# A graph attention kernel: one sorted tile in 64 is stored row by row from SyncE's queue

## The edit

The loop body is lengthened from 8 to 32 units. In units 0 and 16 of each 32 the last of the four tiles (a "single", 50 in all) is left out of GpSimd's scatters. For it VectorE makes the byte offsets (place x 13 x 32), and SyncE copies the tile into a buffer of its own (held), writes the offsets to DRAM and reads them back as one row, loads 16 of them at a time into registers, and stores 16 rows of 416 bytes with each of the 8 pairs that follow, one DMA a row. ScalarE's copy into recs[0] waits for one scatter less and for the copy into held. The windows' numbers are read 16 at a time in place of one for each pair. The end of the sort also waits for all rows. The branch for ScalarE (BY_ACT) is there with 0 rows.

```diff
...
@@ -76,6 +77,19 @@
 AHEAD = RB + 2
 RANK_OF = [NB - 1, NB - 2, NB - 3, *range(NB - 3)]
 NPS = NU // PU
+
+BODY = 32
+APART = BODY // 2
+SINGLE = (0, APART)
+N_SINGLE = 2 * (NCH // BODY)
+BY_ACT, BY_SP = 0, 128
+ACT_ROWS = 8
+SP_ROWS = 16
+STAGE, FETCH, SP_FROM = 6, 7, 8
+ACT_FROM = 9
+ROW_BYTES = ROW * 4
+assert NCH % BODY == NU and APART % NU == 0 and BY_ACT + BY_SP == P
+assert BY_ACT // ACT_ROWS <= APART and BY_SP // SP_ROWS <= APART // PU
 assert SMAX + SX + P <= CE and WP * WG == NCH and NCH % NU == 0 and WG % PU == 0 and NB % (2 * XG) == 0 and NT % 32 == 0
 
 
@@ -543,6 +557,12 @@
 
         recs = [sb(f"recs{c}", [P, CT, REC + DH]) for c in range(NU)]
         qk = [sb(f"qk{i}", [P, CT, DH]) for i in range(NS)]
+        held = [sb(f"held{i}", [P, ROW]) for i in range(2)]
+        thirteen = sb("thirteen", [P, 1], I32)
+        offset = [sb(f"offset{i}", [P, 1], I32) for i in range(2)]
+        offset_row = [sb(f"offset_row{i}", [1, P], I32) for i in range(2)]
+        offset_dram = nc.dram_tensor("offset_dram", (2, P), I32, kind="Internal").ap()
+        rec_bytes = rec_dram.rearrange("r f -> (r f)").unsqueeze(0).bitcast(U8)
 
         def pb(name, shape):
             return ctx.enter_context(nc.psum_tensor(name, shape, F32))
@@ -573,35 +593,70 @@
         units_sent = sem("units_sent")
         wrong_steps, wrong_made, wrong_summed = sem("wrong_steps"), sem("wrong_made"), sem("wrong_summed")
         true_sums, true_rows, true_based = sem("true_sums"), sem("true_rows"), sem("true_based")
+        scaled_13, offset_made, staged, rowed, act_passed, sp_passed = (
+            sem(n) for n in ("scaled_13", "offset_made", "staged", "rowed", "act_passed", "sp_passed"))
+        act_rows_out = [[sem(f"act_rows_out{i}{k}") for k in range(2)] for i in range(2)]
+        sp_rows_out = [[sem(f"sp_rows_out{i}{k}") for k in range(2)] for i in range(2)]
         LOADS = {False: 16 * 3, True: 16 * 2}
         LOADED = {False: 0, True: 16 * 3 * (NCH // NU)}
         PARTS = 7
         PART = NB // PARTS
-        sent = [sum(u * CT + m < REAL_TILES for u in range(c, NCH, NU) for m in range(CT)) for c in range(NU)]
+        sent = [sum(u * CT + m < REAL_TILES for u in range(c, NCH, NU) for m in range(CT)) - (N_SINGLE if c == 0 else 0) for c in range(NU)]
         UNITS = {False: 0, True: NCH}
         PAIRS = {False: 0, True: NP}
 
         HEAD = 2 * NU
 
+        UNROLLED = max(BODY, 4 * NU)
+        TURNS = BODY // NU
+
         def steps(eng, step, head=True):
 
-            for u in range(HEAD if head else 0):
+            for u in range(0 if head else HEAD, UNROLLED):
                 step(u, u % NU, u // NU)
-            with eng.Fori(HEAD // NU, NCH // NU - 1) as it:
-                for j in range(NU):
-                    step(NU * it + j, j, it)
+            with eng.Fori(UNROLLED // BODY, NCH // BODY) as it:
+                for k in range(BODY):
+                    step(BODY * it + k, k % NU, TURNS * it + k // NU, k, it)
             for u in range(NCH - NU, NCH):
                 step(u, u % NU, u // NU)
 
         def pair_steps(eng, step):
 
-            for q in range(HEAD // PU):
+            for q in range(UNROLLED // PU):
                 step(q, q % NPS, q // NPS)
-            with eng.Fori(HEAD // NU, NCH // NU - 1) as it:
-                for j in range(NPS):
-                    step(NPS * it + j, j, it)
+            with eng.Fori(UNROLLED // BODY, NCH // BODY) as it:
+                for k in range(APART):
+                    step(APART * it + k, k % NPS, TURNS * it + k // NPS, k, it)
             for q in range(NP - NPS, NP):
                 step(q, q % NPS, q // NPS)
+
+        def in_body(at, size, k, it):
+            return (at % size, at // size) if it is None else (k, it)
+
+        def single_in(k, it, size, back):
+
+            for i, first in enumerate((0, size // 2)):
+                if (first + back) % size == k:
+                    body = it - (first + back) // size
+                    n = 2 * body + i
+                    if isinstance(n, int) and not 0 <= n < N_SINGLE:
+                        return None
+                    return i, n, body
+            return None
+
+        def rows_landed(eng, i, specials):
+            for by, outs in ((BY_ACT, act_rows_out[i]), (BY_SP, sp_rows_out[i])):
+                for landed in outs if by else ():
+                    eng.wait_ge(landed, 16 * (by // 2) * specials)
+
+        def all_rows_landed(eng):
+            for i in range(2):
+                rows_landed(eng, i, N_SINGLE // 2)
+
+        def row_out(eng, at, row, i, landed):
+            at = eng.snap(at, min_val=0, max_val=(RROWS - 1) * ROW_BYTES)
+            eng.dma_start(rec_bytes[0:1, bass.ds(at, ROW_BYTES)],
+                          held[i][row:row + 1, :].bitcast(U8)).then_inc(landed[row % 2], 16)
 
         def pair_of(j, turn):
             return j // PU, NPS * turn + j // PU
@@ -634,8 +689,45 @@
             z = UNITS[general]
             if general:
                 sp.dma_start(dst_i[:, :], dst_tiles).then_inc(dst_in, 16)
-
-            def step(q, j, turn):
+            windows = [sp.alloc_register(f"window{general}{k}") for k in range(APART)]
+            rows = [sp.alloc_register(f"sp_row{general}{k}") for k in range(SP_ROWS)]
+
+            def stage(i, n, body):
+                sp.wait_ge(offset_made, n + 1)
+                sp.sem_inc(sp_passed, 1)
+                sp.wait_ge(totalled, APART * n + 1)
+                sp.sem_inc(sp_passed, 1)
+                if not (isinstance(body, int) and body < 1):
+                    rows_landed(sp, i, body)
+                sp.dma_start(held[i][:, :], recs[0][:, CT - 1, 0:ROW]).then_inc(staged, 16)
+                sp.dma_start(offset_dram[i].rearrange("(p a) -> p a", a=1), offset[i][:, :]).then_inc(staged, 16)
+
+            def fetch(i, n):
+                sp.wait_ge(staged, 32 * n + 32)
+                sp.dma_start(offset_row[i][:, :], row_of(offset_dram[i])).then_inc(rowed, 16)
+
+            def rows_out(i, n, k):
+                if k == 0:
+                    sp.wait_ge(rowed, 16 * n + 16)
+                    sp.sem_inc(sp_passed, 1)
+                first = BY_ACT + SP_ROWS * k
+                sp.load(rows, offset_row[i][0:1, first:first + SP_ROWS])
+                for r in range(SP_ROWS):
+                    row_out(sp, rows[r], first + r, i, sp_rows_out[i])
+
+            def singles(k, it):
+                for k_out in range(BY_SP // SP_ROWS):
+                    found = single_in(k, it, APART, SP_FROM + k_out)
+                    if found:
+                        rows_out(found[0], found[1], k_out)
+                found = single_in(k, it, APART, STAGE)
+                if found:
+                    stage(*found)
+                found = single_in(k, it, APART, FETCH)
+                if found:
+                    fetch(*found[0:2])
+
+            def step(q, j, turn, k=None, it=None):
                 if starts(q, NPS) and not general:
                     sp.wait_ge(slots_set[j], 2)
                 else:
@@ -646,19 +738,28 @@
                 at_q = bass.ds(q, 1)
                 sp.dma_start(ids_b[j][:, :, :], id_dram[at_q, :, :].partition_broadcast(P).rearrange("p a k e -> p (a k) e")).then_inc(loaded[j], 16)
                 if not general:
-                    w = sp.value_load(win_row[0:1, at_q], min_val=0, max_val=NN - WIN)
+                    if it is None:
+                        w = sp.value_load(win_row[0:1, at_q], min_val=0, max_val=NN - WIN)
+                    else:
+                        if k == 0:
+                            sp.load(windows, win_row[0:1, bass.ds(APART * it, APART)])
+                        w = sp.snap(windows[k], min_val=0, max_val=NN - WIN)
                     sp.dma_start(w_in[j][0:WIN, 0:KV], kv_dram[bass.ds(w, WIN), :]).then_inc(loaded[j], 16)
                     if starts(q, 2 * NPS) and q >= NPS:
-                        for k in parts_at(q - NPS):
-                            x_part_in(sp, k)
+                        for part in parts_at(q - NPS):
+                            x_part_in(sp, part)
                     if isinstance(q, int) and q >= NP - NPS:
                         if q == NP - NPS:
                             sp.wait_ge(x_rows, 16 * PARTS)
                             sp.wait_ge(based, 1)
-                        for k in parts_at(q - (NP - NPS)):
-                            rows_part_out(sp, k)
+                        for part in parts_at(q - (NP - NPS)):
+                            rows_part_out(sp, part)
+                    singles(*in_body(q, APART, k, it))
 
             pair_steps(sp, step)
+            if not general:
+                for q in range(NP, NP + APART):
+                    singles(*in_body(q, APART, None, None))
 
         def send_loop(pool, general):
             z = UNITS[general]
@@ -670,23 +771,29 @@
                     pool.indirect_dma_start(kvg[j % NS][:, m, :], None, kv_dram,
```

(87 more changed lines are left out.)

## The program it belongs to

```python
qkv = x @ qkv_w + qkv_b
q, k, v = qkv[:, :DH].reshape(n, H, D), qkv[:, DH:2*DH].reshape(n, H, D), qkv[:, 2*DH:].reshape(n, H, VD)
s, t = edge_index[0], edge_index[1]
qe = q[s] * scale + (edge_attr @ q_rpe_w + q_rpe_b).reshape(e, H, D)
ke = k[t] + (edge_attr @ k_rpe_w + k_rpe_b).reshape(e, H, D)
ve = v[t] + (edge_attr @ v_rpe_w + v_rpe_b).reshape(e, H, VD)
compat = jnp.einsum('ehd,ehd->eh', qe, ke)
m = jax.ops.segment_max(compat, s, num_segments=n)
ex = jnp.exp(compat - m[s])
den = jax.ops.segment_sum(ex, s, num_segments=n)
attn = ex / (den[s] + 1e-16)
out = jax.ops.segment_sum((ve * attn[..., None]).reshape(e, DIM), s, num_segments=n)
return _layernorm(x + out)
```

## Where the time went without the edit

| | |
|---|---|
| median of 3 runs | 4795.01 us (4794.69 to 4797.51) |
| span of the profiled execution | 4790.5 us |
| PE busy, whole span | 3946.2 us (82%) |
| VectorE busy | 3942.4 us (82%) |
| ScalarE busy | 2673.6 us (56%) |
| GpSimd busy | 3551.7 us (74%) |
| scatters (line 680) | 3223, 3091.2 us busy |
| DMA queue of SyncE (q1) | 195605 packets, 385.17 MB |
| DMA queue of GpSimd (q0) | 123520 packets, 373.41 MB |

### Profiler output for the unedited kernel

How to read it: one execution, slowest core, us unless ns; L and a number is a source line. 1 busy time by engine, 2 the same in 40 slices (tenths; PEclk the granted TensorE clock), 3 DMA queues, 4 the chain that set the end, 5 groups by cost and what they waited for, 6 DMA issues and landing times. The chain is left out here.

```text
span 4790.5 us, 81050 instructions
## 1 busy us (share of the span) xinstructions
PE 3946.2 (82%) x18881; PEld 3597.3 (75%) x18881; DVE 3942.4 (82%) x17278; ACT 2673.6 (56%) x5384; POOL 3551.7 (74%) x3666
## 2 busy tenths in 40 slices
PE   7898888888888888888888888888888888669997
PEld 6887777777777777777777777777777777657775
DVE  7898888888888888888888888888888888769998
ACT  3665555555555555555555555555555555425566
POOL 1677777777777777777777777777777777767887
PEclk6555555555555555555555555555555555579999
DMA  7543333333333333333333333333333333689996
GB/s 194 161 138 131 131 131 131 128 127 130 131 131 131 129 126 130 131 131 131 131 126 128 131 131 131 131 129 127 130 131 131 131 131 128 131 321 385 371 360 256
DMA packets 319201, 759.44 MB, mean 159 GB/s; under 512 B 139232, under 2 KB 197487, under 8 KB 305995
## 3 DMA queue, kind: packets, MB, share of 16 engines
q1 hardware_dynamic: 195605, 385.17, 24.0%
q0 software_dynamic: 123520, 373.41, 21.8%
HBM read 570.54 MB, written 187.75 MB: 158 GB/s over the span
## 5 line engine op out<-in xcount | busy, mean ns | idle before, releaser
L680 POOL DMA_INDIRECT rec_dram<-recs,place_i x3223 | 3091.2, 959 | 1005.3 <-issue 982.8
L844 PE MATMUL ps_feat<-w_in,edge_in 83*128 83x128 f32 x6464 | 1662.2, 439 | 677.5 <-ACT recs L857 676.8
L844 PEld LDWEIGHTS ps_feat<-w_in,edge_in 83*128 83x128 f32 x6464 | 1441.5, 328 | 850.6 <-issue 491.7
L826 PE MATMUL ps_look<-free_rec,lo_hotT 128*128 128x98 f32 x6464 | 1610.1, 431 | 2.5 <-ACT lo_hotT L879 2.5
L719 DVE SCALAR_TENSOR_TENSOR matches<-ids_b,digit,ps_const 128x128 bf16<-128x128 int16 (+3 forms) x3232 | 1570.0, 541 | 0.0
L826 PEld LDWEIGHTS ps_look<-free_rec,lo_hotT 128*128 128x128 f32 x6464 | 1473.8, 333 | 2.8 <-ACT lo_hotT L879 2.8
L857 ACT ACTIVATE recs<-ps_feat 128x512 f32<-128x512 f32 x808 | 481.7, 596 | 1686.0 <-DMA rec_dram<-recs,place_i 1680.0
L740 DVE SCALAR_TENSOR_TENSOR place_i<-first,rank 128x4 int32<-128x4 f32 x808 | 131.4, 163 | 739.7 <-ACT recs L857 739.5
L729 DVE CUSTOM_DVE_ANT_0 picked<-hi_hot,ps_look 128x98 f32<-128x98 bf16 x3232 | 630.2, 251 | 3.3 <-PE ps_look L826 3.3
L704 DVE TENSOR_TENSOR lo_hot<-digit,ps_const 128x1024 bf16<-128x1024 f32 x404 | 490.3, 1214 | 0.0
L879 ACT ACTIVATE lo_hotT<-lo_hotT,one 128x1024 f32<-128x1024 f32 x404 | 463.0, 1146 | 0.1
(11 more groups left out here) (191 smaller groups left out, 2563.5 us busy)
## 6 DMA issues: line engine op xcount, KB each, us to landing
ids_b<-id_dram SPq DMA_DIRECT2D x404, 768.0 KB
rec_dram<-recs,place_i POOLq DMA_INDIRECT x3223, 2.2
edge_in<-in_attr SPq DMA_DIRECT2D x404, 72.0 KB
w_in<-kv_dram SPq DMA_DIRECT2D x404, 24.0 KB
qx_dram<-qx SPq DMA_DIRECT2D x7, 679.0 KB, 13.1
kv_dram<-kvt SPq DMA_DIRECT2D x14, 336.0 KB, 3.6
xt<-in_xT SPq DMA_DIRECT2D x14, 224.0 KB, 3.7
qx<-in_x SPq DMA_DIRECT2D x7, 448.0 KB
```

The costliest lines, as they stand in the source:

```text
L680: pool.indirect_dma_start(rec_dram[:, :], bass.IndirectOffsetOnAxis(place_i[j][:, m:m + 1], 0), recs[j][:, m, 0:ROW], None).then_inc(scatt ...
L826: last = nc.tensor.matmul(ps_look[j % NS][:, m, 0:NB], lo_hotT[jp % 2][:, edges_of(j, m)], free_rec[j % 2][:, :], start=True, stop=True)
L844: last = nc.tensor.matmul(ps_feat[j % 2][:, m, :], edge_in[jp][0:K_ROWS, tile], w_in[jp][0:K_ROWS, :], start=True, stop=True)
```

## On the chip

The kernel now needs 5.0% more time.

The kernel with the change takes 5033.06 us (median of 4 runs, 5027.62 to 5037.39) against 4794.85 us before: a ratio of 1.0496, 95% interval 1.0481 to 1.0511. It is 238 us slower. The profiled executions span 5035.7 and 4790.5 us, 245 us apart. The scatters (now line 784) run from 119.9 to 4426.4 us; before, they ran from 120.1 to 4204.2 us. So 222 us of the loss lie between the first and the last scatter, and 23 us behind it.

The account below looks back on a forecast made before the run. The prediction took GpSimd's scatters to bound the sort, with SyncE fitting narrowly. From 4795 us it took 63 us for 50 scatters and added 15 us at the sort's end: 4747 us, range 4728 to 4790.

Parts of the forecast that it names:

- That GpSimd bounds the sort and each scatter taken from it is worth 1.263 us: In the sort, GpSimd never pauses (3779 of 3780 us); 50 scatters x 1.263 take 63 us off the path.
- That VectorE and TensorE have room: In the sort, TensorE and VectorE, 83% and 81% busy, can follow a faster GpSimd; VectorE slack nearly 1 us a unit.
- That the fourfold loop body costs nothing: In the sort's loop, nothing was taken for the four times longer loop body.
- That a row costs SyncE 0.38 us: SyncE in the sort: 0.23 us issue with 0.05 to 0.19 us register work, about 0.38 us a row.
- That SyncE needs 8.8 us for a pair and so fits into 10.0: SyncE in the sort, per pair: 16 rows 6.1, row numbers 1.1, loads 1.6 us; fits narrowly.
- That the end of the sort gives back 15 us, since 64 rows (25 us) follow the last loads: End of the sort: half the last single's 128 rows follow, partly ahead of the attend stage; 15 us lost.
- The way to the other side, a SyncE that cannot keep up: Sort: register-addressed issue costs 0.48 plus 0.05 us, SyncE needs 11.2 us a pair; about 5225 us; chance of slower 0.21.

## Afterwards

### Why the prediction was wrong

It said 4747 us, faster by 1%; the kernel takes 5033 us.

**Main cause.** SyncE became the pace of the sort. For two singles, 16 pairs, it needs 170.9 us to issue its DMAs, GpSimd 159.1 us for its scatters; before the change the same units took 161.6 us. SyncE waited only 0.8 us in 3500 us for the compute engines, and 9.3 us more in each of 25 rounds make 232 us, where 222 us are found between the first and the last scatter. When ScalarE took 4 of the 16 rows a pair from SyncE, with all else kept, the kernel took 4731.8 us.

**That GpSimd bounds the sort and each scatter taken from it is worth 1.263 us: right.** 50 x 1.263 = 63 us was the forecast gain; with SyncE relieved the kernel is 62 us faster than before (4731.8 against 4794.1 us), and with a single in only one unit of 32 (25 in all) it is 28 us faster (4766.5), where 32 were due. The change itself earned none of it, since GpSimd was no longer the pace.

**That VectorE and TensorE have room: right.** Both were less busy than before, and with ScalarE's help they followed the faster GpSimd.

**That the fourfold loop body costs nothing: wrong in the changed kernel.** At the end of each turn of the body SyncE's next load came some 3.8 us later than elsewhere. While GpSimd is the pace that time is free: the kernel with ScalarE's help has the same body and reaches the full sum. With SyncE as the pace it lies on the path, 24 turns of 3.8 us, by estimate some 90 us.

**That a row costs SyncE 0.38 us: right, with some luck in how it was found.** It was 0.39 us (6.1 us for 16). The line of 0.23 us that was taken for the store of a row is the load of one (more<-more_dram); the stores' own instruction has a median of 0.23 us too.

**That SyncE needs 8.8 us for a pair and so fits into 10.0: the step that failed.** It was mis-sized in two parts. An ordinary pair took 9.9 us: reading 16 row numbers and what surrounds it was 1.7 us and not 1.1, the gap from the last row to the next load (0.4 us) was left out, and some pairs' rows took 6.5 us and not 6.1. And what a single needs beside its rows was not in the sum at all: for two singles twice the staging (1.5 us) and the fetch (0.6 us), some 3.3 us of waiting for the fetched row, 1.3 us more for reading 16 windows, and 3.8 us more at the end of the loop body, 12.6 us in 16 pairs. Together 16 x 9.9 + 12.6 = 171 us stand against the 16 x 8.8 = 141 us forecast and the 159 us available. Taking away the wait for the fetched row alone brought 72 us back (4961.4 us). By these figures it took both parts (an estimate): the ordinary pairs alone are 16 x 9.9 = 158.4 us, just under the 159.1 us, and the uncounted work on top of the forecast pairs is 140.8 + 12.6 = 153.4 us. The margin of 1.2 us a pair was called narrow, and then priced as if it were safe.

**That the end of the sort gives back 15 us, since 64 rows (25 us) follow the last loads: wrong in size, and tied to the main cause.** 23 us were lost behind the last scatter (4426.4 us). 80 rows followed the last loads and took 37 us:

```profile
4400.45 37.23 SPq L658 DMA_DIRECT2D rec_dram<-held  x80
4437.74 0.32 SPq L1169 DMA_DIRECT2D more_dram<-more_i  x1
4444.25 0.23 SPq L1171 DMA_DIRECT2D more<-more_dram  x1
```

GpSimd stood 7.0 us until they had landed, but something else ended later. All engines meet at the end of the sort, and SyncE, which still had to write and fetch the small table (more), came last, at 4451.9 us. So the engines went on 25.7 us after the last scatter, where before the change they went on 4.5 us after it, with SyncE there 26 us ahead. These 21 us are most of the 23. With ScalarE's share the time from the last scatter to the end is 585.6 us, as before the change (586.3), and SyncE was at the meeting 3.5 us ahead: the end costs only when SyncE is late.

**The way to the other side, a SyncE that cannot keep up: right in kind, wrong in how it comes about.** It was tied to a row of 0.53 us and priced at 5225 us. It needed no dearer row, only the work that had not been counted, and it cost 238 us.

**The rival reading, that the gate on the reused buffer costs the time,** looks strong in the profile: ScalarE waits 782 us in 3500 for the offsets of the singles to land, the longest wait in the list. With the gate removed and SyncE's work kept, the kernel took 5078.9 us, not less. Taking away only SyncE's wait for the fetched row left that wait of ScalarE at 781 us, and the kernel was 72 us faster. With SyncE relieved and the gate kept, ScalarE waited 17.5 us for it in the whole run.

The Trainium skill, page "DMA: Bandwidth & Descriptors", section "Issuing engines are not separate DMA queues", says that initiating DMAs on several engines saves only the sequencer's time to initiate them, "which is usually small relative to the DMA itself". The first half agrees with these runs: a quarter of the rows moved to ScalarE changed which sequencer spent the time. The second was no comfort here: 6400 DMAs of 416 bytes at 0.39 us each are 2496 us of SyncE's time, and the time saved on its sequencer decided between 5033 and 4732 us.

### What to carry to other kernels

An engine that only issues DMAs has a time budget too, and the busy shares of the profile do not show it. Before work is moved to it, add up its timeline over one whole period of the change: loads, register reads, staging, waits for its own round trips and the loop's end, and not only the repeated item. Then see whether the sum stays below the present pace. When it is full, the sign is that its own wait for the compute engines has vanished (0.8 us in 3500 here, against 382 us with ScalarE's help). The longest wait elsewhere, 782 us here, may be only the place where its lateness shows.

### What was not expected of the hardware

- Writing 128 offsets of 4 bytes from 128 partitions to DRAM took 7.7 to 10.0 us from issue to landing, while the copy of 52 KB issued with it landed in 1.9 us. The cause was not tested. The scatters beside it are late too. In the kernel before, the last scatter of a unit landed 2.4 us after its issue (median, 300 to 4000 us; 3.7 at most); in the changed kernel the 38 that were issued in the 4 us after such a write took a median of 11.5 us. In the kernel with ScalarE's help they took 10.5 us, and GpSimd did not pause for it.
- A read of 16 registers from SBUF took 1.43 us on SyncE (median of 327), 0.99 to 1.65.
- At the end of SyncE's body of 16 pairs the next load came 4.2 us after the last DMA's issue, where it comes 0.35 us after it in the middle of the body:

```profile
2133.86 0.22 SPq L707 DMA_DIRECT2D offset_row<-offset_dram  x1
2138.25 0.31 SPq L736 DMA_DIRECT2D edge_in<-in_attr  x1
```

The Trainium skill, page "Runtime: NRT & Kernel Launch", section "Instruction fetch mechanics", says that a taken branch whose target is outside the two pages of instructions at hand must fetch it before execution goes on. SyncE's trace agrees: behind the branch at 2134.21 its next instruction comes 3.6 us later, a packet of the instruction queue (q14) starts in this gap at 2135.9 (one does in each of the 20 such gaps from 500 to 4000 us), and q14 moved 3.63 MB in the run against 0.39 MB before. The gap was 4.0 us (median of the 20), with 987 instructions of SyncE recorded in a turn of the loop; in the kernel before, with 62, it was 0.13 us. Length is not all of it: VectorE's turn has 748 instructions and goes on 0.08 us after its branch, and with ScalarE's help SyncE's turn is shorter (802) and its gap longer (5.4 us). No run here changed the length of the body alone.
